# An LSTM and a GRU in segments: GRU input sums stored and brought back, rough state products in 12 steps

**Profiler page.** How to read it: one execution, slowest core, us unless ns; L and a number is a source line. 1 busy time by engine, 2 the same in 40 slices (tenths; PEclk the granted TensorE clock), 3 DMA queues, 4 the chain that set the end, 5 groups by cost and what they waited for, 6 DMA issues and landing times.

```text
span 1371.2 us, 87518 instructions; the slowest of 8 cores (1364.7 to 1371.2 us)
## 1 busy us (share of the span) xinstructions
PE 1217.6 (89%) x40868; PEld 1206.1 (88%) x40868; DVE 913.8 (67%) x2627; ACT 379.0 (28%) x964; POOL 294.0 (21%) x671
## 2 busy tenths in 40 slices
PE   0167799999999999999999999999999999787785
PEld 0157799999999999999999999999999999677775
DVE  4977778875876665656566565656565666566665
ACT  0333322442332222322222232322222222222222
POOL 0011100311222212111222222222222222222222
PEclk9999999999999999999999999999999999999998
DMA  9800000000000000000000000000000000000000
GB/s 280 302 2 4 3 5 4 5 5 5 5 5 4 5 5 5 5 5 5 5 12 12 4 13 12 4 12 5 12 12 5 12 12 4 11 11 11 18 12 13
DMA packets 5268, 29.82 MB, mean 22 GB/s; under 512 B 800, under 2 KB 800, under 8 KB 2848
## 3 DMA queue, kind: packets, MB, share of 16 engines
q1 hardware_dynamic: 4896, 24.14, 5.4%
HBM read 19.94 MB, written 4.19 MB: 18 GB/s over the span
## 4 chain that ended last, share of the span: by engine, by line
PE 77%; DVE 14%; ACT 4%; POOL 2%; issue 2%; DMA 1%; DVEq 0%; POOLq 0%; SPq 0%; ACTq 0%
PE ps L316 77%; DVE pre L842 3%; DVE g_pre L842 2%; ACT g_gates L510 2%; DVE arena L819 1%; DVE piece_max L775 1%; DMA xs<-in_x 1%; ACT gates L510 1%; POOL keep L654 1%; POOL x_parts L627 1%; DVE rh L924 1%; DVE rh_parts L929 1%; DVE largest L796 1%; ACT za L540 1%; DVE h_parts L895 1%
## 5 line engine op out<-in xcount | busy, mean ns | idle before, releaser
L316 PE MATMUL ps<-x_parts,arena 128*128 128x64 f16 x20096 | 625.1, 194 | 49.0 <-POOL x_parts L627 38.3
L316 PEld LDWEIGHTS ps<-x_parts,arena 128*128 128x128 f16 x20096 | 604.6, 98 | 55.4 <-POOL x_parts L627 41.1
L316 PE MATMUL ps<-h_parts,arena 128*128 128x64 f16 x12032 | 370.3, 193 | 31.4 <-DVE h_parts L895 22.3
L316 PEld LDWEIGHTS ps<-h_parts,arena 128*128 128x128 f16 x12032 | 359.4, 98 | 34.2 <-DVE h_parts L895 24.6
L842 DVE TENSOR_REDUCE g_pre<-ps 128x128 f32<-128x384 f32 (+1 forms) x340 | 161.8, 491 | 269.2 <-PE ps L316 269.2
L842 DVE TENSOR_REDUCE pre<-ps 128x128 f32<-128x384 f32 x416 | 225.4, 553 | 61.7 <-PE ps L316 60.5
L510 ACT ACTIVATE g_gates<-g_pre,back_half 128x128 f32<-128x128 f32 (+1 forms) x200 | 75.8, 389 | 520.9 <-DVE g_pre L842 520.9
L510 ACT ACTIVATE gates<-pre,back_half 128x128 f32<-128x128 f32 x312 | 125.3, 402 | 261.1 <-DVE pre L842 258.4
L316 PE MATMUL ps<-g_parts,arena 128*128 128x64 f16 x4704 | 152.7, 193 | 5.0 <-DVE g_parts L964 4.5
L316 PEld LDWEIGHTS ps<-g_parts,arena 128*128 128x128 f16 x4704 | 144.2, 98 | 5.7 <-issue 5.3
L625 POOL CAST x_parts<-xs 128x128 f16<-128x128 f32 (+1 forms) x192 | 57.9, 302 | 282.4 <-PE ps L316 245.0
(11 more groups left out here) (86 smaller groups left out, 787.9 us busy)
## 6 DMA issues: line engine op xcount, KB each, us to landing
arena<-in_weights SPq DMA_DIRECT2D x15, 1024.0 KB, 34.2
xs<-in_x SPq DMA_DIRECT2D x1, 4096.0 KB, 17.4
out<-y SPq DMA_DIRECT2D x16, 256.0 KB, 2.5
h_raw<-in_h SPq DMA_DIRECT2D x1, 2.0 KB, 1.7
bias_raw<-in_biases SPq DMA_DIRECT2D x1, 16.0 KB, 3.2
```

The source lines that it names most:

```text
L316: ins = mm(out_tile(m)[:, 0:2, :].rearrange("p k s -> p (k s)"), part(piece, w)[:, n * D + m * P:n * D + (m + 1) * P], state[:, n, :, :].r ...
```

**Timings so far.**

- time before: 1371.39 us, median of 3 (1371.35 to 1371.8)
- profiled execution: 1372.89 us, span 1371.2 us (slowest of 8 cores)
- TensorE matmul: 1217.6 us busy (89%), x40868
- VectorE: 913.8 us (67%)
- ScalarE: 379.0 us (28%)
- GpSimd: 294.0 us (21%)
- chain that ended last: PE 77%, DVE 14%, ACT 4%, POOL 2%
- PE busy, last six of 40 slices: 7 8 7 7 8 5 tenths
- DMA: 29.82 MB in all

**Task.**

```python
# x (2, 2048, 512); two layers, each added to its input
def lstm(x, h, Wx, Wh, b):            # per time step
    a = x_t @ Wx + h @ Wh + b         # 4 gates of 512
    c = f * c + i * g;  h = o * tanh(c)
def gru(x, h, ...):                   # per time step
    z = sigmoid([x_t, h] @ Wz + bz);  r = sigmoid([x_t, h] @ Wr + br)
    cand = tanh([x_t, r * h] @ Wh + bh)
    h_new = (1 - z) * h + z * cand    # this is the output
    h = tanh(h_new @ Wp + bp) if (t + 1) % 4 == 0 else h_new
x = x + lstm(x);  x = x + gru(x)
```

**Change tried.** The sums (bias and input product, high and low parts added) of the first 24 GRU steps are made by three more VectorE reduces a step, held in a ring of four in SBUF, and written to HBM. In these 24 steps and in the last 24, ScalarE copies the sums into a fourth slot of the gate's PSUM bank, the state product begins its own accumulation, and the reduce takes slots 1 to 3 instead of 0 to 2. The last 24 steps have no input products and no splits of x1 any more; their sums are loaded back. The state products are rough in 12 steps instead of 8; the input products and the propagation product are rough in none (before: in the first 8). The PSUM layout is slot by tile instead of tile by slot. The halving of h on VectorE goes: the weight piece of C's state product is scaled by half instead.

```diff
-GRU_ROUGH = 8
+GRU_ROUGH = 12
+KEPT = 3 * COLS
+KEPT_RING = 4
...
+        kept = sb("kept", [P, KEPT_RING, 3, N, SEGS])
...
+        def slots(b):
+            return ps[:, b, :].rearrange("p (k m s) -> p k m s", k=4, m=N)
+        def fast_slots(k, g, tiles, halved):
+            return slots(fast_bank(g, tiles.start, halved))[:, k:k + 3, tiles, :]
+        def kept_input(q):
+            return q < GRU_WARM or q >= L
+        def kept_index(q):
+            return q if q < L else GRU_WARM + q - L
...  (SyncE)
+            for q in range(GRU_WARM):
+                sp.wait_ge(kept_made, 3 * (q + 1))
+                if q:
+                    sp.wait_ge(kept_stored, 16 * q)
+                sp.dma_start(kept_store[:, q * KEPT:(q + 1) * KEPT],
+                             kept[:, q % KEPT_RING].rearrange("p g n s -> p (g n s)")).then_inc(kept_stored, 16)
+            def bring_back(n):
+                sp.wait_ge(c_kept, 2 * (GRU_WARM + n - KEPT_RING + 1))
+                sp.dma_start(kept[:, n % KEPT_RING].rearrange("p g n s -> p (g n s)"),
+                             kept_store[:, n * KEPT:(n + 1) * KEPT]).then_inc(kept_back[n % KEPT_RING], 16)
...  (TensorE)
-                               piece, state, first, last, q < GRU_ROUGH, ready, made)
+                               piece, state, first, last, q < GRU_ROUGH and not first, ready, made)
-                ins = gru_product(g, q, gru_x(g), x1_parts[:, q % 2], True, False)
-                if g == C_:
-                    ins.then_inc(x1_used, 1)
+                ins = gru_product(g, q, gru_x(g), x1_parts[:, q % 2], True, kept_input(q))
+                ins.then_inc(x1_mm, 1)
+            def gru_input(g, q):
+                if kept_input(q):
+                    back_in, of_each = {R_: (r_kept, 2), Z_: (z_kept, 1), C_: (c_kept, 2)}[g]
+                    pe.wait_ge(back_in, of_each * (kept_index(q) + 1))
-                gru_product(R_, q, gru_h(R_), state, False, True, ready, r_mm)
-                gru_product(Z_, q, gru_h(Z_), state, False, True).then_inc(z_mm, 1)
+                gru_input(R_, q)
+                gru_product(R_, q, gru_h(R_), state, kept_input(q), True, ready, r_mm)
+                gru_input(Z_, q)
+                gru_product(Z_, q, gru_h(Z_), state, kept_input(q), True).then_inc(z_mm, 1)
             for q in range(L - 1, GRU_STEPS):
                 gru_rz(q)
-                if q >= HALVED:
-                    gru_x_products(C_, q)
                 gru_c(q)
-                more = q + 1 < GRU_STEPS
-                if more:
-                    gru_x_products(R_, q + 1)
                 if gru_prop(q):
                     gru_p(q)
-                if more:
-                    gru_x_products(Z_, q + 1)
...  (ScalarE)
+            def put_back(g, q):
+                n = kept_index(q)
+                if q < L:
+                    act.wait_ge(kept_made, 3 * q + 1 + g)
+                else:
+                    act.wait_ge(kept_back[(q - L) % KEPT_RING], 16 * ((q - L) // KEPT_RING + 1))
...
+                for tiles in pieces_of(g, halved):
+                    nc.scalar.copy(fast_slot(3, g, tiles, halved),
+                                   kept[:, n % KEPT_RING, g, tiles]).then_inc(done, of_each // len(pieces_of(g, halved)))
             for q in range(L - 1, GRU_STEPS):
                 gru_gate(R_, q, back_half[:, 1:2])
+                if more:
+                    put_back(R_, q + 1)
                 gru_z(q)
                 gru_gate(C_, q, back[:, 1:2])
+                if more:
+                    put_back(Z_, q + 1)
+                    put_back(C_, q + 1)
...  (VectorE, at the end of each of the first 24 steps)
+            def keep_inputs(q):
+                if q >= KEPT_RING:
+                    dve.wait_ge(kept_stored, 16 * (q - KEPT_RING + 1))
+                if q >= KEPT_RING:
+                    dve.wait_ge(c_kept, 2 * (q - KEPT_RING + 1))
+                for g in (R_, Z_, C_):
+                    dve.wait_ge(x1_mm, 3 * q + 1 + g)
+                    fast_total(kept[:, q % KEPT_RING, g], fast_slots(0, g, WHOLE[0], False), kept_made)
-                v.tensor_scalar(h_half[:], gru_before(q), 0.5, None, ALU.mult).then_inc(g_half, 1)
```

More of the change, by code:

```diff
@@ L52, with segments_kernel @@
 TOLERANCE = 2.0 ** -20
-def segments_kernel(nc, x, h0, weights, biases, x1_store, out):
+def segments_kernel(nc, x, h0, weights, biases, x1_store, kept_store, out):
     T = x.shape[1] // N
@@ L130, in segments_kernel @@
         state_back = sb("state_back", [P, 1])
-        weight_scale = sb("weight_scale", [P, 2])
+        weight_scale = sb("weight_scale", [P, 3])
         weight_back = sb("weight_back", [P, 2])
@@ L149, in segments_kernel @@
             sem(f"l_{n}") for n in ("gate_mm", "gate_sum", "gate_tanh", "uv_made", "c_made", "c_tanh", "o_made", "x1_made"))
-        x1_split, x1_ready, x1_used, g_high, g_ready, g_half = (
-            sem(f"g_{n}") for n in ("x1_split", "x1_ready", "x1_used", "high", "ready", "half"))
+        x1_split, x1_ready, x1_used, g_high, g_ready = (
+            sem(f"g_{n}") for n in ("x1_split", "x1_ready", "x1_used", "high", "ready"))
         r_mm, z_mm, c_mm, p_mm, r_sum, z_sum, c_sum, p_sum, r_tanh, z_tanh, cand_tanh, p_tanh = (
@@ L158, in segments_kernel @@
         halves_ready, g_summed, out_made, out_stored = (sem(f"g_{n}") for n in ("halves_ready", "summed", "out_made", "out_stored"))
+        x1_mm, kept_made, kept_stored, r_kept, z_kept, c_kept = (
+            sem(f"g_{n}") for n in ("x1_mm", "kept_made", "kept_stored", "r_kept", "z_kept", "c_kept"))
+        kept_back = [sem(f"g_kept_back{n}") for n in range(KEPT_RING)]
         near_made, near_mm, verdict = (sem(n) for n in ("all_near_made", "all_near_mm", "verdict"))
@@ L217, in groups, with scale_of @@
             return L // CHUNK if main else 0
+        def scale_of(i):
+            n = 2 if i == gru_h(C_) else int(i >= LSTM_PIECES)
+            return weight_scale[:, n:n + 1]
         def judged(eng):
@@ L257, in _ @@
                 sp.dma_start(arena[:, i + SHIFT, :], weights[:, i * PIECE:(i + 1) * PIECE]).then_inc(loaded[i], 16)
+            for q in range(GRU_WARM):
[4 more added lines that the diff above has]
+                             kept[:, q % KEPT_RING].rearrange("p g n s -> p (g n s)")).then_inc(kept_stored, 16)
+            sp.wait_ge(kept_stored, 16 * GRU_WARM)
+            def bring_back(n):
+                sp.wait_ge(c_kept, 2 * (GRU_WARM + n - KEPT_RING + 1))
+                sp.dma_start(kept[:, n % KEPT_RING].rearrange("p g n s -> p (g n s)"),
+                             kept_store[:, n * KEPT:(n + 1) * KEPT]).then_inc(kept_back[n % KEPT_RING], 16)
+            for n in range(KEPT_RING):
+                bring_back(n)
             for k in range(L // CHUNK):
                 q = GRU_WARM + k * CHUNK
+                for n in range(q - L + KEPT_RING + 1, q - L + KEPT_RING + 1 + CHUNK):
+                    if KEPT_RING <= n < GRU_WARM:
+                        bring_back(n)
                 sp.wait_ge(out_made, (k + 1) * CHUNK)
@@ L315, in product @@
                             for w in range(parts):
-                                ins = mm(out_tile(m)[:, 0:2, :].rearrange("p k s -> p (k s)"),
-                                         part(piece, w)[:, n * D + m * P:n * D + (m + 1) * P],
-                                         state[:, n, :, :].rearrange("p k s -> p (k s)"),
+                                ins = mm(out_tile(m), part(piece, w)[:, n * D + m * P:n * D + (m + 1) * P], state[:, n, :, :],
                                          start=first and m in begins and n == w == 0,
@@ L337, in lstm_x_products @@
                         pe.wait_ge(gate_sum, 4 * (i - 1) + k + 1)
-                    ins = product(lambda m: bank(g)[:, m], ONE_BANK, lstm_x(g), x_parts[:, i % 2], True, False, i < LSTM_ROUGH)
+                    ins = product(lambda m: slots(g)[:, 1:3, m, :], ONE_BANK, lstm_x(g), x_parts[:, i % 2], True, False, i < LSTM_ROUGH)
                 ins.then_inc(x_used, 1)
@@ L345, in lstm_h_products @@
                         pe.wait_ge(low_made, lstm_h(g) + 1)
-                    product(lambda m: bank(g)[:, m], ONE_BANK, lstm_h(g), h_parts, False, True, i < LSTM_ROUGH).then_inc(gate_mm, 1)
+                    product(lambda m: slots(g)[:, 1:3, m, :], ONE_BANK, lstm_h(g), h_parts, False, True, i < LSTM_ROUGH).then_inc(gate_mm, 1)
             def gru_product(g, q, piece, state, first, last, ready=None, made=None):
                 halved = q >= HALVED
-                return product(lambda m: bank(fast_bank(g, m, halved))[:, m], TWO_BANKS if halved and g != Z_ else ONE_BANK,
-                               piece, state, first, last, q < GRU_ROUGH, ready, made)
+                return product(lambda m: slots(fast_bank(g, m, halved))[:, 1:3, m, :], TWO_BANKS if halved and g != Z_ else ONE_BANK,
+                               piece, state, first, last, q < GRU_ROUGH and not first, ready, made)
```

(78 more changed lines are left out.)

23 lines of the change are left out of this document (6 added, 17 removed).

**After the run.** The kernel now needs 1.7% more time.

The changed kernel took 1395.59 us (median, 1395.48 to 1396.62) against 1371.6 us before on the same chip: ratio 1.0173, 95% interval 1.0155 to 1.0190, so 24 us slower. The forecast was 1366 us, within 1352 to 1378.

What follows compares the result with a forecast made beforehand. TensorE bounds the overlapped layers, the chain of state products, sums, tanh and state the tail. About 28 us gained, less 6.6 (rough steps) and 2 (sums), gives 1352 us at full clock; with some 14 for half clock, likeliest 1366, range 1352 to 1378.

Steps and rivals of the forecast that it cites:

- the rough steps: State products rough in 12 GRU steps: leave out 576 matmuls where 800 were left out, costing 6.6 us.
- The gain of the tail at full clock: Last 24 GRU steps without input products: 1.35 us for each of 18 plain steps, about 28 us gained in all.
- The half clock: Tail steps: TensorE idle time over 2 us brings the 1.2 GHz level, 0.8 us a step where it strikes, some 14 us.
- the rows that the forecast named: Kernel before, tail: granted clock 0.66 over 5 us after 1.85 us idle, 0.50 after the last step's 2.04 us.
- The cost of keeping the sums: First 24 GRU steps: sums and copies before the state products cost about 2 us, on propagation steps.
- The other side: Half clock through all tail steps costs over 24 us, time 1378 us; chance of slower 0.28.
- the direction that the forecast held likeliest: Whole kernel: faster by over 0.2%, chance 0.56.

**Why the prediction was wrong.**

**The main cause, missed: the rough steps were lost.** The forecast took the description at its word: 12 steps of rough state products leave out 576 matmuls where 800 were left out before, so 224 matmuls come back, 6.6 us. In truth all 800 came back. The condition `q < GRU_ROUGH and not first` asks for a product that does not begin its accumulation, and in every step below 24 the state product now begins it. The counts say so: 40868 - 2304 + 800 = 39364, the number in the profile after. 800 x 29.4 ns is 23.5 us, and the kernel before with its rough steps switched off and nothing else changed was 22 us slower (ratio 1.0161, interval 1.0136 to 1.0186), nearly the whole measured loss (1.0173). With the condition mended, so that the R, Z and C state products of 12 steps have 16 matmuls, the changed kernel's ratio fell from 1.0173 to 1.0048. This step failed in the reading of the diff, not of the profile: the flag was read in the place where it was added and not followed to the calls, which the same diff had changed to pass `kept_input(q)` for it.

**The gain of the tail at full clock: right in mechanism and step, a little high in the sum.** The forecast put 28 us on it, from the last step before the change, which has no input products behind it and takes 5.94 us, against 7.29 us for the others. With the clock held up by matmuls that nothing reads, the step of the changed kernel took 5.94 us. The tail took 183.9 us against 208.6 (medians of the eight cores; on the slowest cores 182.3 against 211.4), so 25 to 29 us less. It is far under the some 68 us of TensorE work removed: three plain steps and one with a propagation product went from 30.70 to 26.36 us, because TensorE still waits there for the chain of sum, tanh and state, behind which most of the input products had been hidden.

**The half clock: expected, but the term too small.** The forecast expected that longer idle times of TensorE would bring the 1.2 GHz level, at 0.8 us a step where it struck, 14 us in all. With 2.37 us idle before each plain step's state products (1.52 us before the input products, in the kernel before) the 64 matmuls of R and Z took 3.5 us instead of 2.03 and the plain step 6.80 us instead of 5.94. So the price of a plain step, 0.86 us, was right, and it struck in 17 of the 18 plain steps, about 15 us. What the 14 us left no room for is the steps with a propagation product: one took 10.14 us (from 1253.96 to 1264.10 us) against 8.52 us in the tail with its gaps filled (1256.39 to 1264.91), 1.6 us each and some 10 us for six. Filling the idle time took the tail from 206.5 to 183.9 us (slowest cores: 207.3 to 182.3): the term is 23 to 25 us. The Trainium skill, "TensorE: Matmul & The Clock Gate", section "A second HAM failure mode: psum-queue depth-cycling", tells of a kernel whose short idle times between groups of matmuls make the clock swing between its two levels; the trace here agrees, with half clock for the 64 matmuls after the idle time and full clock for the 32 that follow, in each plain step from 1240 us on.

One row that was to carry this term was misread. The forecast took the 0.50 of 1362 to 1364 us in the kernel before as the clock after the last step's 2.04 us of idle time. No matmul ran in that window. The 32 matmuls that followed the idle time took 1.09 us, full clock, and the window over them reads 0.96:

```profile
1360.80:1361.90 1.10, 1.07 (x32) 1.00 (x32) 0.42 (x3) 0.00 (x0) 0.64 (x2) 0.96 0.00 0
```

Of the rows that the forecast named, one block alone bears the expectation of half clock, the one after 1.85 us of idle time that took 3.25 us (on cores 0 and 4 the same block, after the same 1.85 us, took 2.04 us). It came true, but with less behind it than the forecast says.

**The cost of keeping the sums: small, as forecast, but under-sized.** 2 us had been expected. By the traces the first 24 steps took 323.6 us in the changed kernel and 319.2 us in the kernel before without rough steps (medians of the eight cores): 4.4 us. On the slowest core 1.3 us between 345 and 680 us are waits of TensorE for the copies into PSUM; the rest wasn't told apart. Leaving out all 48 transfers of the sums made no measurable difference (ratio 1.0163 against 1.0173).

**The sum.** Forecast: -28 + 6.6 + 2 + 14 = -5.4 us. By the medians of the traces: -24.7 (tail at full clock) + 22.1 (lost rough steps) + 4.4 (keeping) + 22.6 (half clock) = +24.4 us, against 24 us measured. Of the error of 29.8 us the rough steps are 15.5, the clock 8.6, the tail's gain 3.3 and the keeping 2.4.

**The other side as it was named.** Half clock through the whole tail, ending at 1378 us, was only part of why the kernel became slower. It was enough for a small loss: with the R, Z and C state products really rough in 12 steps the changed kernel took 1382.51 us against 1376.19 us for the kernel before beside it, slower by 0.48% (interval 0.33 to 0.63%). On the 1371.6 us that the kernel before took beside the changed one, that ratio is an estimated 1378 us. So even the kernel that the description tells of would not have been faster, the direction that the forecast held likeliest.

**What to carry to other kernels.**

When a condition hangs on a flag that is passed down (here "this product begins the accumulation"), go to every call and see what the change makes of the flag; a count of instructions in the profile, compared with the count that the description implies, finds such a slip at once. Work that hides behind a chain of other engines can also be what keeps TensorE's clock up, as here: before removing it, look at how long the idle time becomes, at how little is left between two idle times, and at what the profile's granted clock did for the matmuls behind such idle times. Here about 25 us were gained and 23 given back, and useless matmuls in the gaps brought some 20 us of time back. And compare a stretch on all cores of two traces: one core against another was off by up to 5 us here, more than the smallest terms.

**What was not expected of the hardware.**

The clock fell and rose again in every plain step, in a pattern that locked to the step: 64 matmuls in 3.5 us after 2.37 us of idle time, and then 32 in 1.10 us at full clock. Over 1240 to 1300 us of the changed kernel the mean granted clock was 0.72. Within one step it was 0.50 over the 64 matmuls, 1.00 over the 32, still 1.00 through most of the idle time that follows, and 0.50 again as the next matmuls began:

```profile
1240.00:1300.00 60.00, 39.52 (x832) 38.52 (x832) 39.19 (x170) 22.05 (x87) 11.82 (x24) 0.72 0.12 37
...
1240.50:1243.50 3.00, 3.00 (x60) 3.00 (x58) 1.65 (x8) 0.95 (x4) 1.06 (x2) 0.50 0.23 66
1243.70:1244.70 1.00, 1.00 (x36) 0.95 (x33) 0.63 (x2) 0.23 (x1) 0.00 (x0) 1.00 0.00 0
1244.80:1246.90 2.10, 0.00 (x0) 0.00 (x0) 1.77 (x9) 1.44 (x7) 0.46 (x1) 1.00 0.00 0
1247.10:1247.30 0.20, 0.16 (x4) 0.19 (x5) 0.17 (x2) 0.00 (x0) 0.00 (x0) 0.50 0.00 0
```

It did not fall after every idle time: the step at 1211.12 ran its 64 matmuls in 2.03 us after 1.72 us idle, the next, after 2.33 us, in 3.23 us. Nor was the length of the idle time just ahead all that counted. In the kernel before, blocks of 64 ran at full clock (2.04 us) after 1.52 us idle, as the one at 1260.92 us. In the changed kernel 64 matmuls took 3.49 us after 1.44 us idle; ahead of that idle time stood only 32 matmuls, and ahead of them another 1.72 us idle:

```profile
1231.02 1.09 PE L358 MATMUL ps<-g_parts,arena 128*128 128x64 f16 x32 [1.72 <-DVE g_parts L1030]
1233.55 3.49 PE L358 MATMUL ps<-prop_parts,arena 128*128 128x64 f16 x64 [1.44 <-DVE prop_parts L1070]
```
